# Rows of small embedding tables picked as whole table rows with a mask, instead of one plane for each place

**Profiler page.** How to read it: one execution, slowest core, us unless ns; L and a number is a source line. 1 busy time by engine, 2 the same in 40 slices (tenths; PEclk the granted TensorE clock), 3 DMA queues, 4 the chain that set the end, 5 groups by cost and what they waited for, 6 DMA issues and landing times.

```text
span 194.1 us, 6045 instructions
## 1 busy us (share of the span) xinstructions
PE 175.9 (91%) x2630; PEld 134.9 (70%) x2630; DVE 153.3 (79%) x173; ACT 75.9 (39%) x212; POOL 119.3 (61%) x120
## 2 busy tenths in 40 slices
PE   6369696995999997999999999969999999999994
PEld 2168583574669885887788779757887696686682
DVE  3479927918799999999999999999699878868000
ACT  3296549113343244435335334703340252350232
POOL 2787777744835777777778777787758777400000
PEclk9999998599699999999999999999999999999999
DMA  4986948903969998494769487837661870000000
GB/s 79 337 246 120 272 132 256 154 9 108 237 240 333 297 356 195 90 370 154 194 200 303 121 209 276 267 87 173 227 220 18 218 226 9 6 0 3 0 0 0
DMA packets 14578, 32.70 MB, mean 169 GB/s; under 512 B 6499, under 2 KB 10448, under 8 KB 11472
## 3 DMA queue, kind: packets, MB, share of 16 engines
q1 hardware_dynamic: 9717, 29.95, 50.9%
q0 software_dynamic: 3712, 0.96, 5.1%
q10 hardware_dynamic: 1124, 1.43, 2.3%
HBM read 32.28 MB, written 0.05 MB: 167 GB/s over the span
## 4 chain that ended last, share of the span: by engine, by line
PE 71%; issue 2%; ACT 2%; DVE 0%
PE bank L773 18%; PE bank L700 15%; PE bank L706 14%; PE bank L728 12%; PE bank L761 5%; PE bank L693 4%; PE bank L714 1%; PE bank L752 1%; PE bank L686 0%; ACT tower L546 0%; ACT ids_b L540 0%; ACT e_cols L569 0%; ACT tower L548 0%; DVE e L446 0%; ACT y_rows L552 0%
## 5 line engine op out<-in xcount | busy, mean ns | idle before, releaser
L420 POOL DMA_INDIRECT e<-tbl_dram,ids_all x116 | 119.1, 1027 | 48.3 <-issue 32.9
L509 DVE TENSOR_TENSOR prod<-x,bank 128x2048 f32<-128x2048 f32 x40 | 91.0, 2277 | 13.2 <-issue 9.5
L437 DVE TENSOR_SCALAR onehot<-ids_b 125x2304 bf16<-125x2304 f16 (+5 forms) x90 | 52.3, 627 | 1.6 <-ACT ids_b L540 1.0
L728 PEld LDWEIGHTS bank<-parts,onehot 125*128 125x128 bf16 x1248 | 35.6, 97 | 10.0 <-issue 6.1
L728 PE MATMUL bank<-parts,onehot 125*128 125x48 bf16 x1248 | 37.0, 185 | 4.5 <-issue 2.9
L773 PE MATMUL bank<-prod,m_w 128*32 128x256 f32 x640 | 40.8, 397 | 0.0
L700 PE MATMUL bank<-tower,w_z 128*128 128x256 f32 x128 | 31.4, 389 | 0.0
L706 PE MATMUL bank<-tower,w 128*128 128x256 f32 x128 | 30.5, 381 | 0.1
L773 PEld LDWEIGHTS bank<-prod,m_w 128*32 128x32 f32 x640 | 19.9, 113 | 13.2 <-issue 3.6
L700 PEld LDWEIGHTS bank<-tower,w_z 128*128 128x128 f32 x128 | 23.1, 190 | 5.2 <-ACT tower L602 2.3
L706 PEld LDWEIGHTS bank<-tower,w 128*128 128x128 f32 x128 | 23.3, 191 | 3.4 <-ACT tower L546 0.5
(11 more groups left out here) (47 smaller groups left out, 65.6 us busy)
## 6 DMA issues: line engine op xcount, KB each, us to landing
x<-x_dram SPq DMA_DIRECT2D x16, 1024.0 KB
x<-x_dram SPq DMA_DIRECT2D x16, 512.0 KB
ids_b<-ids_half_dram SPq DMA_DIRECT2D x4, 576.0 KB, 6.3
e<-tbl_dram,ids_all POOLq DMA_INDIRECT x116, 3.9
prod<-windows_c_dram ACTq DMA_DIRECT2D x1, 768.0 KB, 6.3
prod<-windows_c_dram ACTq DMA_DIRECT2D x1, 512.0 KB, 4.4
w_z<-w_z_dram SPq DMA_DIRECT2D x1, 512.0 KB
w<-w_dram SPq DMA_DIRECT2D x1, 512.0 KB
```

Source lines behind the costliest of these rows:

```text
L420: nc.gpsimd.indirect_dma_start(out=e[:, tile, f * D:(f + 1) * D], out_offset=None, in_=t[f"tbl_{f}"][:, :], in_offset=bass.IndirectOffsetO ...
L437: nc.vector.tensor_scalar(onehot[:, at % NPLANE, lo:hi, :], ids_b[0:TP, n % 2, lo:hi, :], float(k), None, ALU.is_equal).then_inc(hot_made, 1)
L509: nc.vector.tensor_tensor(prod[:, s % NPROD, :].rearrange("p (q b) -> p q b", q=HP), x0[:, tile % NX, :].rearrange("p (q b) -> p q b", q=H ...
L728: made = nc.tensor.matmul(out, onehot[:, PLANE_AT[n, lo, k] % NPLANE, j, bt * P:(bt + 1) * P], parts[:, KT_AT[f] + k, :, :], start=k == 0 ...
```

**Old kernel.**

| | before |
|---|---|
| time, median of 3 runs (range) | 195.0 us (194.98 to 197.28) |
| the profiled execution: its own time, span | 196.4 us, 194.1 us |
| TensorE busy | 175.9 us, 91% |
| VectorE busy | 153.3 us, 79% |
| GpSimd busy | 119.3 us, 61% |
| ScalarE busy | 75.9 us, 39% |
| granted TensorE clock, mean | 0.974 |

**Task.**

```python
e = jnp.stack([tbl_0[ids[:, 0]], tbl_1[ids[:, 1]], ..., tbl_15[ids[:, 15]]], axis=1)   # (2048, 16, 16)
# every pair of the 16 rows of e and the 39 rows of r_x0: A of the first, Bm of the second
z = jnp.einsum('bnh,bnd,nk,khd,kd->bkh', A, Bm, alpha, w, hv[..., 0])
h = jnp.concatenate([z.reshape(2048, -1), dense_ctx], axis=1)
h = jnp.maximum(h @ W_top1 + b_top1, 0.0)
h = jnp.maximum(h @ W_top2 + b_top2, 0.0)
y = h @ W_top3
```

**Patch.** The nine hot fields are picked in every half-chunk by one plane, which says only which partition (row of places) an id lies in. The id is divided by 8 or 10 and rounded, on VectorE, for all samples at the start. A matmul for each field, tile and part brings out all 8 or 10 places of that partition at once, 128 or 160 columns wide, and the three parts are summed in PSUM. A mask over the places, made from the ids with samples on the partitions, is multiplied in on VectorE while PSUM is read; a reduction over the places then writes `e`. The picks of a half-chunk become six fills of two PSUM banks. The second pack's bf16 parts are split off by VectorE and no more by TensorE; ScalarE no more subtracts the partition from the ids. `PLANES`, `PICKS` and `KEEPS` place planes, fills and masking in the steps; in the loop of TensorE `pick_rows(i)` stands where `pick_rows(*plane)` stood.

```diff
+G = 1
+GROUP = {f: KT[f] // G for f in HOT}
+KINDS = [[1, 2, 5, 12], [4, 7, 10, 13, 15]]
+PLACES = [GROUP[fs[0]] for fs in KINDS]
+OF_KIND = slice(HOT.index(KINDS[0][0]), HOT.index(KINDS[0][-1]) + 1)
+assert HOT[OF_KIND] == KINDS[0] and all(GROUP[f] == PLACES[kind] for kind in range(2) for f in KINDS[kind])
+MASK_AT = [0, len(KINDS[0]) * PLACES[0]]
+N_MASK = MASK_AT[1] + len(KINDS[1]) * PLACES[1]
+N_PLACES = max(PLACES)
...
+ROUND = float(3 << 22)
...
+FILLS = []
+FIRST_FILLS = {}
+for _n in range(8):
+    _fills = [((0,), (slice(0, 3), slice(0, 0))), ((1,), (slice(0, 3), slice(0, 0))), ((0, 1), (slice(0, 0), slice(0, 1))),
+              ((0,), (slice(3, 4), slice(1, 3))), ((1,), (slice(3, 4), slice(1, 3))), ((0, 1), (slice(0, 0), slice(3, 5)))]
+    FIRST_FILLS[_n] = len(FILLS)
+    FILLS += [(_n, *fill) for fill in _fills]
+FIRST_FILLS[8] = len(FILLS)
...
+PLANE_STEPS = {1: [1], 2: [4], 3: [7], **{n: [UH * (n - 1) - 4] for n in range(4, NH)}}
+PICK_STEPS = {1: [2, 2, 2, 2, 3, 3], 2: [5, 6, 6, 7, 7, 8], 3: [8, 9, 9, 10, 10, 11],
+              **{n: [UH * (n - 1) + at for at in (-3, -2, -2, -1, -1, 0)] for n in range(4, NH)}}
+KEEP_STEPS = {1: [2, 2, 3, 3, 3, 3], 2: [6, 6, 7, 7, 8, 8], 3: [9, 9, 10, 11, 12, 12],
+              **{n: [UH * (n - 1) + at for at in (-2, -2, -1, 0, 1, 1)] for n in range(4, NH)}}
+PLANES, PICKS, KEEPS = {}, {}, {}
 for _n in range(1, NH):
-    _steps = range(1, 3) if _n == 1 else range(4, 7) if _n == 2 else range(7, 11) if _n == 3 else range(UH * (_n - 1) - 4, UH * (_n - 1) + 1)
-    _most = max(KT.values())
-    for _k in range(_most):
-        PLANES.setdefault(_steps[_k * len(_steps) // _most], []).append((_n, *hot_with(_k, 0, end_hot(_n)), _k))
-    KEEPS[_steps[-1] + (1 if _n == 1 else 2)] = _n
-ALL_PLANES = [plane for s in sorted(PLANES) for plane in PLANES[s]]
-PLANE_AT = {(n, lo, k): at for at, (n, lo, hi, k) in enumerate(ALL_PLANES)}
-
-PLANES_BY = {n: max(at for at, plane in enumerate(ALL_PLANES) if plane[0] == n) + 1 for n in range(NH)}
-FIRST_PLANES = sum(n == 0 and lo < N_FIRST for n, lo, hi, k in ALL_PLANES)
+    for _g in range(G):
+        PLANES.setdefault(PLANE_STEPS[_n][_g], []).append((_n, _g))
+    for _i in range(6):
+        PICKS.setdefault(PICK_STEPS[_n][_i], []).append(FIRST_FILLS[_n] + _i)
+        KEEPS.setdefault(KEEP_STEPS[_n][_i], []).append(FIRST_FILLS[_n] + _i)
...
-        parts = sb("parts", [TP, KT_ALL, 3, D], bf16)
+        parts = sb("parts", [TP, 3, KT_ALL, D], bf16)
...
-        onehot = sb("onehot", [TP, NPLANE, len(HOT), HB], bf16)
+        onehot = sb("onehot", [TP, 2, G, len(HOT), HB], bf16)
...
-            def make_plane(n, lo, hi, k):
-                if k == 0 and n == 0 and lo == 0:
-                    dve.wait_ge(t_emptied, FIRST_JOBS)
-                elif k == 0 and n < PE_IDS:
-                    dve.wait_ge(t_emptied, last_ids(n) + 1)
-                elif k == 0:
-                    dve.wait_ge(ids_rel, n - PE_IDS + 1)
-                at = PLANE_AT[n, lo, k]
-                if at >= NPLANE:
-                    dve.wait_ge(hot_used, at - NPLANE + 1)
-                nc.vector.tensor_scalar(onehot[:, at % NPLANE, lo:hi, :], ids_b[0:TP, n % 2, lo:hi, :],
-                                        float(k), None, ALU.is_equal).then_inc(hot_made, 1)
-
-            def keep_rows(n, packs):
-                dve.wait_ge(hot_used, FIRST_PLANES if (n, packs) == (0, [0]) else PLANES_BY[n])
-                for p in packs:
-                    for first, places, fields, apart in (SUM_RUNS if n < NH - 1 else LAST_RUNS)[p]:
-                        src = bass.AP(o_bank[p], first * D, [[512, P], [3 * SUM_W, 2], [fields * D, places], [1, fields * D], [SUM_W, 3]])
-                        dst = bass.AP(e, 2 * n * EC + SUMS[p][first] * D, [[NT * EC, P], [EC, 2], [apart * D, places], [1, fields * D]])
+            def make_plane(n, g, pack=None):
+                lo, hi = (0, len(HOT)) if pack is None else (N_FIRST * pack, N_FIRST if pack == 0 else len(HOT))
+                if g == 0 and n >= PE_IDS:
+                    dve.wait_ge(in_ids_b[n], 16)
+                elif g == 0:
+                    dve.wait_ge(t_emptied, FIRST_JOBS if pack == 0 else last_ids(n) + 1)
+                if g == 0 and n >= 2:
+                    dve.wait_ge(rows_picked, FIRST_FILLS[n - 1])
+                nc.vector.tensor_scalar(onehot[:, n % 2, g, lo:hi, :], ids_b[0:TP, n % 2, lo:hi, :],
+                                        row_of[0:TP, 0:1], float(g), ALU.subtract, ALU.is_equal).then_inc(hot_made, 1)
+
+            def keep_rows(i):
+                n, tiles, kinds = FILLS[i]
+                lo, nt = 2 * n + tiles[0], len(tiles)
+                dve.wait_ge(rows_picked, i + 1)
+                if i in (0, FIRST_FILLS[1]):
+                    dve.wait_ge(mask_made, 1 if i == 0 else 2)
+                if i >= 2:
+                    dve.wait_ge(rows_kept, i - 1)
+                at = 0
+                for kind, cut in enumerate(kinds):
+                    m, fs = PLACES[kind], KINDS[kind][cut]
+                    if len(fs) == 0:
+                        continue
+                    step = cut.step or 1
+                    size = len(fs) * m * D
+                    for tile in range(nt):
+                        cols = slice(at * nt + tile * size, at * nt + (tile + 1) * size)
+                        on = bass.AP(mask, (lo + tile) * N_MASK + MASK_AT[kind] + cut.start * m, [[NT * N_MASK, P], [step * m, len(fs)], [1, m], [0, D]])
+                        made = nc.vector.tensor_tensor(masked[:, i % 2, cols].rearrange("p (f m d) -> p f m d", m=m, d=D),
+                                                       o_bank[i % 2][:, cols].rearrange("p (f m d) -> p f m d", m=m, d=D), on, ALU.mult)
+                    at += size
+                made.then_inc(rows_masked, 1)
+                dve.wait_ge(rows_masked, i + 1)
+                at = 0
+                for kind, cut in enumerate(kinds):
+                    m, fs = PLACES[kind], KINDS[kind][cut]
+                    for first, number, apart in runs(fs):
+                        src = bass.AP(masked, i % 2 * 512 + at * nt + first * m * D, [[2 * 512, P], [len(fs) * m * D, nt], [m * D, number], [1, D], [D, m]])
+                        dst = bass.AP(e, lo * EC + fs[first] * D, [[NT * EC, P], [EC, nt], [apart * D, number], [1, D]])
+                        if nt == 1:
+                            src = bass.AP(masked, i % 2 * 512 + at + first * m * D, [[2 * 512, P], [m * D, number], [1, D], [D, m]])
+                            dst = bass.AP(e, lo * EC + fs[first] * D, [[NT * EC, P], [apart * D, number], [1, D]])
                         made = nc.vector.tensor_reduce(dst, src, AX.X, ALU.add)
+                    at += len(fs) * m * D
                 made.then_inc(rows_kept, 1)
 
-            def split_off(n):
-
-                ks = slice(0, PACK_K[0])
-                dve.wait_ge(table_split, n + 1)
-                nc.vector.tensor_tensor(first_rest[n], table[:, ks, :] if n == 0 else first_rest[0], parts[:, ks, n, :],
-                                        ALU.subtract).then_inc(first_left, 1)
+            def split_off(p, n):
+
+                ks = slice(KT_AT[PACKS[p][0]], KT_AT[PACKS[p][0]] + PACK_K[p])
+                dve.wait_ge(table_split, 3 * p + n + 1)
+                nc.vector.tensor_tensor(rests[p][n], table[:, ks, :] if n == 0 else rests[p][0], parts_of(p, n),
+                                        ALU.subtract).then_inc(table_left, 1)
+
+            def group_ids(at, lo, hi):
+
+                nc.vector.tensor_scalar(ids_q[:, lo:hi], ids_hot[:, lo:hi], inverse[:], -0.45, ALU.mult, ALU.add).then_inc(ids_scaled, 1)
+                dve.wait_ge(ids_scaled, at + 1)
+                nc.vector.tensor_scalar(ids_half[:, lo:hi], ids_q[:, lo:hi], ROUND, -ROUND, ALU.add, ALU.add).then_inc(ids_cast, 1)
+
+            def make_mask(at, lo, hi):
+
+                every = [(m, KINDS[kind], first, number, apart, sum(map(len, KINDS[:kind]))) for kind, m in enumerate(PLACES)
+                         for first, number, apart in runs(KINDS[kind])]
+                for m, fs, first, number, apart, col in every:
+                    ids = ids_all[:, lo:hi, fs[first]:fs[first] + (number - 1) * apart + 1:apart]
+                    made = nc.vector.tensor_scalar(id_q[:, lo:hi, col + first:col + first + number], ids, 1.0 / m, -0.45, ALU.mult, ALU.add)
+                made.then_inc(place_made, 1)
+                dve.wait_ge(place_made, 3 * at + 1)
+                nc.vector.tensor_scalar(id_r[:, lo:hi, :], id_q[:, lo:hi, :], ROUND, -ROUND, ALU.add, ALU.add).then_inc(place_made, 1)
+                dve.wait_ge(place_made, 3 * at + 2)
+                for m, fs, first, number, apart, col in every:
+                    ids = ids_all[:, lo:hi, fs[first]:fs[first] + (number - 1) * apart + 1:apart]
+                    cols = slice(col + first, col + first + number)
```

(165 more changed lines are left out.)

42 lines of the change are left out of this document (17 added, 25 removed).

**Predicted.** VectorE was taken to bound the middle: about five half-chunks at +1.2 us of work plus 0.6 to 1.2 us of waits, some +10 us, the last one more, the start about +1 us, giving 206 us, range 198 to 213.

**After the run.** New time over old: 1.142, so slower.

| | before | changed |
|---|---|---|
| time, median of 10 runs (range) | 195.5 us (193.5 to 197.3) | 222.6 us (221.5 to 224.2) |
| ratio, 95% interval | | 1.142 (1.136 to 1.147) |
| the profiled execution: its own time, span | 196.4 us, 194.1 us | 223.7 us, 221.7 us |
| TensorE busy | 175.9 us, 91% | 177.0 us, 80% |
| VectorE busy | 153.3 us, 79% | 178.4 us, 80% |

The kernel became 27.1 us slower. The forecast of 206 us had the direction, and 11 us of these 27.1. Some executions of a kernel fall into a slower state, a few per cent longer; the ratios and the times of the experiments leave them out, and the traced execution of the kernel in "The places side by side" is such a one (span 213.7 us, 209.0 to 209.8 in the others), so of it only durations and steady stretches are used.

A forecast was written before the change was run, and what follows sets the result against it.

The forecast's parts named there:

- VectorE is full in the middle, so added work lands in the time: Middle of the run: VectorE busy 19.82 and 19.78 of 20 us, TensorE 20.00, so added work lengthens the time.
- A masking or reducing instruction costs 145 ns and 1.05 ns a column: VectorE's read-out, per half-chunk: 2560 columns passed twice in 20 instructions, 8.3 us, plus 0.7 for the plane, against 7.8.
- Each of the six self-waits costs 0.1 to 0.2 us: Each fill makes VectorE wait for its own masked product; estimated without a profile row, 0.6 to 1.2 us added.
- 2.1 us more a half-chunk: Half-chunks at VectorE's limit: +1.2 us of work and 0.6 to 1.2 us of waits each; about five, some +10 us.
- The start: about +1 us, as VectorE has idle time there: Start: loses 17 small planes, gains masks, quotients and splitting on VectorE, idle 3.66 us of 40 to 50 us.
- TensorE gains up to 2.6 us a half-chunk, hidden behind VectorE: Picking matmuls: 4.0 us for 160 become 1.4 to 4.0 for 54; if TensorE's order held the middle, about 187 us.

The follow-up runs named there:

- The places side by side: Changed kernel with the masked product written so that an embedding column's 8 or 10 places lie side by side, nothing left out: 211.4 us, ratio 1.084.

**Why the forecast had the direction and missed the size.**

The main cause of the 27.1 us is VectorE's read-out of the picked rows: a masked product and a reduction for each fill of a PSUM bank. It is more work than the planes that it replaces, and unlike them it cannot be done ahead of TensorE. With the read-out cut to 6 of the 8 or 10 places, so that VectorE had about the volume of before, the kernel took 207.3 us instead of 222.6: 15.3 us are volume. The 12 us left lie almost wholly before the tower of half-chunk 2. Moving one fill in TensorE's order and keeping its clock up took 3.9 us of them; the others were not separated.

- **"VectorE is full in the middle, so added work lands in the time": right.** VectorE was busy for 61.6 of 62.2 us in three steady half-chunks. With the read-out shortened there, they took 53.3 us.
- **"A masking or reducing instruction costs 145 ns and 1.05 ns a column": right for the product, wrong for the reduction.** The product of 480 columns took 652 ns. The reduction of 512 elements took 1019 ns, at 1.7 ns each, since it read SBUF in steps of 64 bytes. The read-out measured 9.3 us of busy time a half-chunk (30.5 and 44.0 us over eight), not 8.3. With the places written side by side and nothing else changed, the same reduction took 688 ns and the kernel 211.4 us. This one layout was 11.2 of the 27.1 us, and is a part of the 15.3 us of volume. The forecast took a rate from reductions that read PSUM (in steps of 320 bytes) and used it for a walk through SBUF. The Trainium skill ("SBUF — State Buffer", section "Door 1: The DMA port swizzle") states that SBUF has lines of 16 bytes, and that each access that crosses to a new one pays. By that rule a float32 walk in steps of 64 bytes pays every time; the traces agree, with 1.7 ns against 1.06.
- **"Each of the six self-waits costs 0.1 to 0.2 us": wrong.** VectorE sat idle 1.6 us before all 80 reductions together, 0.2 us a half-chunk where the forecast had 0.6 to 1.2. This error hid the one before it in the steady stretch: the forecast had 2.1 us more a half-chunk, VectorE's busy time rose by 2.4, and the time by 1.8 (62.2 less 56.7, over three). That the two errors nearly cancelled is luck. The three are not alike either: the last, for which the kernel before picked only seven fields, took 2.9 us more, the two others 1.3 on average.
- **"The start: about +1 us, as VectorE has idle time there": this is the step that failed.** The tower of half-chunk 0 started 13.9 us later (69.2 instead of 55.2 us): 12.9 of the 16.6 us by which the forecast was short. The next two half-chunks took 8.7 us more, where 2.1 each had been forecast. The forecast set masks, quotients and splitting against the planes that fall away (17; by the trace of before it is 18), and let the idle time take the rest. VectorE had 8.7 us more work there, and its idle time did not take it but rose from 18.0 to 23.2 us. That idle time was a place for planes, which need only ids and can be made while TensorE is elsewhere. A read-out needs the matmul first, and the second fill after it needs the read-out. TensorE stopped for 4.8 us before the sixth fill, behind two products of 2.28 us on VectorE; the weight sums and id broadcasts stood behind that fill, and then VectorE stopped for 5.3 us. Moving that one fill behind them started the tower 5.6 us sooner (0.9 of them already ahead of the fill), with VectorE's work unchanged, and the time was 218.5 us. With the read-outs of the first three half-chunks cut to one place, VectorE had 2.4 us less work in the opening than before the change, and the tower still started 5.5 us late. So at most 8.5 of the 13.9 us go with the volume of the read-out; of the others the moved fill shows that its place behind the matmuls is a cause.
- **The clock was not in the forecast.** After TensorE had been busy for only 3.5 of the 12 us from 19 to 31 us, the granted clock was 0.50 from 26 to 37 us, which is 1.2 of 2.4 GHz, and eight weight matmuls took 3.73 us. With matmuls of zeros in the idle stretches it stayed at 1.00, they took 1.95 us, and the tower started 3.7 us sooner (0.9 of them already ahead of it); the kernel took 220.8 us, a step that the timing alone does not separate from 222.6. The Trainium skill ("TensorE: Matmul & The Clock Gate", section "What's actually happening") says that the gate halves the clock of an array that has been idle and activity releases it; the trace agrees, with 0.50 after the stop and 1.00 with the zeros.
- **"TensorE gains up to 2.6 us a half-chunk, hidden behind VectorE": right in kind, too high in size.** With VectorE's load taken away, a steady half-chunk took 17.8 us on a full TensorE, against 18.4 before the change in one with nine fields picked and TensorE full. The 54 new picks took 4.3 us, 80 ns each, and the 160 old ones 4.7 us, 29 ns each and not the 25 of the row in the chain.

What stays open: with the layout mended, the fill moved and ten matmuls of zeros, the kernel took 206.6 us, 11.1 more than before. Its trace, with 11.6 us more span, puts 6.2 of them before the tower of half-chunk 0 and 5.3 between it and that of half-chunk 2. VectorE has 5.3 us more busy time in the first stretch (42.5 to 37.2) and 1.6 in the second. Which part is the handshakes of half-chunk 1, with four fills in one step, was not separated. The changed kernel's trace shows where to look: its read-out of half-chunk 1 ends at 60.4 us, and only then go on ScalarE, TensorE and VectorE.

```profile
60.44 0.91 ACT L655 COPY e_cols<-e 128x128 f32<-128x128 f32 x4 [6.89 <-DVE e L489]
...
61.89 0.68 PE L760 MATMUL bank<-ids_half,pick 9*125 9x256 f16 x2 [3.88 <-ACT ids_b L628]
...
67.70 4.49 DVE L599 TENSOR_TENSOR prod<-x,bank 128x2048 f32<-128x2048 f32 x2 [4.30 <-issue]
```

With everything mended these two last stops were still 3.24 and 4.04 us, and before the change 2.39 and 1.51 us at the same place. No run took them away.

**What to carry to other kernels.**

Work that an engine does before a matmul can be done ahead in its idle time; work that reads the result cannot, and when two banks are in turn a read-out that stands behind long instructions stops TensorE with all that is queued behind it (for 4.8 us here). So idle time in the profile is room only for work whose inputs are there already: ask of each added instruction whether it feeds or follows. Here a reduction of 512 elements took 1019 or 688 ns by the byte step of its operand in SBUF alone. So price a reduction by memory and byte step as well as by its element count, and write the intermediate so that the reduced dimension lies side by side.

**What the runs showed of the hardware that had not been expected.**

- A float32 reduction on VectorE took 1.70 to 1.72 ns an element when it read SBUF in steps of 64 bytes, and 1.06 ns in steps of 4 bytes (1019 and 688 ns for 512 elements). Reductions that read PSUM in steps of 320 bytes took 1.05 ns an element.
- A masked product that read PSUM in steps of 64 bytes was no slower than one that read it in steps of 4: 652 ns for 480 columns both times.
- A wait of VectorE for its own last product left 1.6 us of idle time before 80 reductions, in 48 waits: some 30 ns a wait.
